# Two attention layers on eight cores: lagging products of the last stage in pieces of 512 columns

## The edit

A key tile had four pieces of lagging products, each with 256 columns (half a bank) for both halves of the partitions, one in every second slot. Now it has two pieces, each with the 512 columns of a bank, one in every fourth slot. Each group of four tiles still has a gap of three more slots before its last pieces: the last two of sixteen, and now the last one of eight. The count that VectorE waits for at the end follows. `PIECES` also sets the counts on which ScalarE and GpSimd wait before they write a kept buffer again, and `FILL_AFTER` sets where, in the first eight tiles, the small products stand that only keep TensorE busy (`WARM_AFTER`).

```diff
-    PIECES = [(k, c) for k in range(OWN_BLOCKS) for c in range(2)]
-    PW1 = BANK // 2
+    PIECES = [(k, 0) for k in range(OWN_BLOCKS)]
+    PW1 = BANK
...
             elif pieces < GT1 * len(PIECES):
                 at = ready + (GROUPS[i + 1].stop - tiles.stop) * NJ * n // pieces
             else:
-                at = ready + 2 * n + 3 * (n >= 14)
+                at = ready + 4 * n + 3 * (n >= 7)
             if at < T * NJ:
                 FILL_AFTER[divmod(at, NJ)] = (tiles.start + n // len(PIECES), n % len(PIECES))
...
             def add_own(k):
-                dve.wait_ge(fill_mm, len(PIECES) * (T - 1) + 2 * (k + 1))
+                dve.wait_ge(fill_mm, len(PIECES) * (T - 1) + k + 1)
```

## The program it belongs to

```python
def layer0(x, Wg, bg, Wt, bt, Wp, bp, Wo, bo):
    xf = x.reshape(b, c, n)
    g, theta, phi = proj(Wg, bg), proj(Wt, bt), proj(Wp, bp)      # 32 channels
    att = softmax(einsum('bcn,bcm->bnm', theta, phi), axis=-1)
    y = einsum('bnm,bcm->bcn', att, g)
    return einsum('bcn,oc->bon', y, Wo) + bo + x

def layer1(x, Wq, bq, Wk, bk, Wv, bv):
    q = einsum('dc,bcn->bnd', Wq, xf) + bq                        # 8 channels
    k = einsum('dc,bcn->bdn', Wk, xf) + bk
    v = einsum('dc,bcn->bdn', Wv, xf) + bv                        # 64 channels
    attn = softmax(einsum('bnd,bdm->bnm', q, k), axis=-2)
    return einsum('bcm,bnm->bcn', v, attn) + x
```

## Baseline

| what | us |
|---|---|
| time, median of 3 runs | 1869.33 (1866.7 to 1885.1) |
| time of the profiled execution | 1877.52 |
| its span, slowest core | 1875.7 |
| spans of its eight cores | 1862.1 to 1875.7 |
| PE busy | 1750.5 (93%) |
| DVE busy | 1805.0 (96%) |
| ACT busy | 1732.4 (92%) |
| POOL busy | 393.2 (21%) |

### Its profile

How to read it: one execution, slowest core, us unless ns; L and a number is a source line. 1 busy time by engine, 2 the same in 40 slices (tenths; PEclk the granted TensorE clock), 3 DMA queues, 4 the chain that set the end, 5 groups by cost and what they waited for, 6 DMA issues and landing times.

```text
span 1875.7 us, 26421 instructions; the slowest of 8 cores (1862.1 to 1875.7 us)
## 1 busy us (share of the span) xinstructions
PE 1750.5 (93%) x9486; PEld 901.8 (48%) x9486; DVE 1805.0 (96%) x1911; ACT 1732.4 (92%) x2403; POOL 393.2 (21%) x569
## 2 busy tenths in 40 slices
PE   9999999999999999999999988888888888888888
PEld 6677666665444444444444444433333333333333
DVE  6889999998999999999999989999999999999998
ACT  7888888889999999999999969999999999999997
POOL 3373221002222122222222221101111010101111
PEclk8888999999999999999999999999999999999999
DMA  5000000003444244442443440000000000000000
GB/s 112 1 1 1 1 1 2 1 1 56 71 71 70 52 69 69 67 71 53 69 71 64 65 93 1 1 1 1 0 1 1 1 1 1 1 1 1 1 1 13
DMA packets 45307, 54.19 MB, mean 29 GB/s; under 512 B 4168, under 2 KB 43352, under 8 KB 45176
## 3 DMA queue, kind: packets, MB, share of 16 engines
q0 software_dynamic: 29328, 40.71, 13.3%
q1 hardware_dynamic: 15848, 11.79, 3.0%
HBM read 2.87 MB, written 0.59 MB: 2 GB/s over the span
## 4 chain that ended last, share of the span: by engine, by line
PE 56%; ACT 29%; issue 8%; DVE 7%; POOL 0%; ACTq 0%; DVEq 0%; POOLq 0%
ACT ps L872 19%; PE ps L471 18%; PE ps L543 17%; PE ps L552 15%; DVE negm L970 4%; ACT p_third L872 4%; ACT p_late L872 3%; PE ps L516 2%; ACT p_early L872 1%; DVE psum_p L957 1%; PE ps L658 1%; PE ps L711 1%; DVE absd L919 1%; ACT p L809 1%; PE ps L690 1%
## 5 line engine op out<-in xcount | busy, mean ns | idle before, releaser
L970 DVE TENSOR_REDUCE negm<-ps 128x1 f32<-128x1024 f32 x648 | 740.9, 1216 | 11.9 <-PE ps L658 11.3
L658 PE MATMUL ps<-qs,th 128*128 128x512 f32 x1296 | 475.0, 448 | 103.5 <-ACT ps L872 62.6
L872 ACT ACTIVATE ps<-ps,negm 128x1024 f32<-128x1024 f32 x432 | 470.1, 1088 | 1.4 <-DVE negm L970 0.9
L809 ACT ACTIVATE p<-ps 128x1024 f32<-128x1024 f32 x432 | 411.3, 1027 | 25.3 <-PE ps L543 22.8
L957 DVE TENSOR_TENSOR psum_p<-p,psum_p 128x1536 f32<-128x1536 f32 (+1 forms) x286 | 429.8, 1555 | 4.1 <-ACT p L809 4.1
L919 DVE CUSTOM_DVE_ANT_1 absd<-ps,absd 128x920 f32<-128x920 f32 (+1 forms) x360 | 380.2, 1115 | 27.5 <-PE ps L471 25.4
L471 PE MATMUL ps<-psd,th 128*128 128x460 f32 (+3 forms) x1440 | 386.9, 413 | 2.5 <-DVE part L919 1.7
L543 PE MATMUL ps<-th,ph 98*128 98x512 f32 x1296 | 363.1, 415 | 2.0 <-DVE part L919 1.4
L658 PEld LDWEIGHTS ps<-qs,th 128*128 128x128 f32 x1296 | 193.6, 188 | 356.1 <-ACT ps L872 222.1
L757 ACT ACTIVATE absd<-ps 128x920 f32<-128x920 f32 (+1 forms) x360 | 328.2, 940 | 29.3 <-PE ps L471 14.6
L471 PEld LDWEIGHTS ps<-psd,th 128*128 128x128 f32 (+1 forms) x1440 | 258.4, 199 | 125.8 <-DVE part L919 61.3
(11 more groups left out here) (109 smaller groups left out, 948.1 us busy)
## 6 DMA issues: line engine op xcount, KB each, us to landing
q<-p POOLq DMA_DIRECT2D x138, 192.0 KB, 3.0
q<-p_more POOLq DMA_DIRECT2D x69, 192.0 KB, 3.0
x_sb<-x SPq DMA_DIRECT2D x9, 256.0 KB, 6.2
qs<-warm SPq DMA_DIRECT2D x12, 144.0 KB, 2.4
th<-warm SPq DMA_DIRECT2D x1, 1152.0 KB, 14.9
psd<-warm SPq DMA_DIRECT2D x1, 1152.0 KB, 20.0
qs<-warm SPq DMA_DIRECT2D x1, 1152.0 KB, 8.4
qs<-qk SPq DMA_DIRECT2D x12, 96.0 KB, 2.2
```

What stands on the lines that cost most here:

```text
L658: mm = nc.tensor.matmul(buffer(r)[:, c, :], th[:, t * 128:(t + 1) * 128], qs[:, at:at + BANK], start=True, stop=True)
L809: nc.scalar.activation(p_pair(pair)[:, j * 2 * BANK:(j + 1) * 2 * BANK], ps[:, bank:bank + 2, :].rearrange("p a n -> p (a n)"), ACT.Exp).t ...
L872: nc.scalar.activation(to, scores, ACT.Exp, bias=negm[:, s, n, j:j + 1], accum_out=ssum[:, s, n, j:j + 1]).then_inc(t_exp, 1)
L970: nc.vector.tensor_reduce(negm[:, s, n, j:j + 1], buffer(r).rearrange("p a n -> p (a n)"), AX.X, ALU.max, negate=True).then_inc(t_max, 1)
```

## On the chip

New time over old: 1.040, so slower.

The changed kernel took 1944.3 us (median; the lowest run 1941.7 us) against 1868.0 us for the kernel before (median of four executions): the ratio is 1.040, with a 95% interval of 1.0375 to 1.043. It is slower by about 76 us, and so above the range of the forecast. In some executions the cores of one die had a lower clock and took up to 8% longer: the ratios leave these out, the medians don't, so where the two differ the ratio counts.

What follows compares the result with a forecast made beforehand. The prediction took the last stage to be bound by a closed ring of three score buffers through VectorE, ScalarE and TensorE. About 0.28 us for each of 144 pieces, 40 us on 1869 us, gave 1909 us, range 1879 to 1931 us.

Steps and rivals of the forecast that it cites:

- a closed ring: Last stage: scores, maximum, exponential, then the buffer is written again; TensorE has time to spare, but its order matters.
- 0.39 us if a part is fixed: Scores behind a joined piece: delayed about 0.58 us more, or 0.39 us if a third of 0.58 us is fixed.
- hidden by slack: Scores behind a piece end at 1406.44, the maximum starts near 1406.65: 0.21 us to spare, deducted from the delay.
- 0.28 us a piece: Wait of VectorE for each of 144 pieces, taken between 0.18 us and 0.37 us; 40 us in all.
- Three maxima that last 3.46 us together: VectorE behind a piece: three maxima take 3.46 us from 1405.50, so the second starts near 1406.65.
- an average slot of 1.163 us: Last stage: a stretch of 600 us holds 516 maxima, so a slot lasts 1.163 us; VectorE idles 6.8 us in the stretch.
- the ring can't win the wait back: ScalarE in the last stage: the exponential has only 0.05 us of slack and runs without gaps, so waits stay.
- a flush is a precedent: Last stage: a flush's 16 short products hold TensorE 1.09 us, and maxima wait 0.47 us at each of 14 flushes.
- nothing else costs time: Outside the ring: table, load and transfer times elsewhere don't change; no size was added for them.
- fewer instructions might make a joined piece so much cheaper: Joined piece, rival: next scores at most 0.21 us later, hidden by slack; time stays 1869 us; within 1% chance 0.13.

## Review

### Why the prediction was wrong

The direction and the mechanism held: the kernel got slower by a wait of VectorE for scores that a longer piece delays, and ScalarE behind it. The size was missed: 40 us were forecast, and about 76 us came. The main cause is that joined pieces hold TensorE for 1.01 us instead of 0.58 us, and that all of these 0.43 us land on a closed circle of four slots: a maximum, its exponential, the scores that wait for the buffer this frees, the piece behind them, the next scores, and their maximum. It took 4.53 us, and takes 4.96 us. With products of zeros added that held the clock at full speed, the last stage took 63 us longer than before the change, near 0.43 us times 144 pieces, 62 us; without them it took 72 us longer, and the 10 us between are the cost of short falls of TensorE's clock. A kernel with holds of 1.00 us, nothing added and no such falls agrees: 65 us longer. The last 4 us of the 76 are not resolved.

- That the stage is a closed ring in which the order on TensorE counts, not its load: right. TensorE's busy time in 600 us fell from 510 to 453 us on the same core, and the stage became 72 us longer.
- That a piece of twice the columns delays the next scores by up to 0.58 us more, or by 0.39 us if a part is fixed: the truth, 0.43 us, is near the second. The fixed part is 0.15 us, from 0.58, 0.69, 0.79 and 1.01 us for 256, 320, 384 and 512 columns.
- That 0.21 us of this are hidden by slack, leaving 0.28 us a piece: **this is the step that failed**. There is no slack in the steady part. Pieces that hold TensorE 0.11, 0.21 and 0.43 us longer made the period of four slots 0.11, 0.21 and 0.43 us longer. Had the sum used 0.43 us without a deduction, it would have been 62 us instead of 40 us. The reason is that the circle with a hold of 0.58 us takes 4.53 us, as long as ScalarE needs for four exponentials at its own pace of 1.13 us: whatever is added to the hold is added to the period.
- How the false slack arose. Three maxima that last 3.46 us together were taken to start 1.153 us apart. But a maximum lasts 1.19 to 1.22 us and overlaps its follower, so the starts are closer, 1.13 us in the steady part. The second of the three starts at 1406.61 and not near 1406.65, which is 0.04 of the 0.21 us:

```profile
1406.61 1.21 DVE L970 TENSOR_REDUCE negm<-ps 128x1 f32<-128x1024 f32 x1
```

So the scores that ended at 1406.44 were 0.17 us ahead of it. That gap belongs to the place: the piece that was read stands just behind a flush and the sums of a group. Behind the next piece of the kernel before, in the steady part, the scores end at 1409.96, and their maximum starts at 1410.00 (core 0):

```profile
1408.64 0.65 PE L690 MATMUL ps<-p_early,vw 128*64 128x256 f32 x4
1409.23 0.73 PE L658 MATMUL ps<-qs,th 128*128 128x512 f32 x2
1410.25 0.73 PE L658 MATMUL ps<-qs,th 128*128 128x512 f32 x2 [0.29 <-ACT ps L872]
```

```profile
1410.00 1.22 DVE L970 TENSOR_REDUCE negm<-ps 128x1 f32<-128x1024 f32 x1
```

The 0.04 us between them are the way from one engine to the other; after the change a maximum that waits for its scores starts 0.03 us behind them. The gap ahead of the maximum in a slot without a piece, 0.16 us here (scores to 1410.98, maximum from 1411.14), is no reserve either: the piece behind these scores uses it up.

- That an average slot of 1.163 us is the pace: misleading, though the sum didn't hang on it. The steady slot is 1.133 us; a group of 36 takes 41.98 us, which is 1.2 us more than 36 such slots, as a flush stands in each.
- That the ring can't win the wait back: right. Once in four slots VectorE idles 0.34 us, and the rest of the 0.43 us is the overlap that its maxima lose.
- That a flush is a precedent, as the maxima wait 0.47 us at each of its holds of 1.09 us: it was near the 0.43 us that a piece costs, nearer than the 0.28 us taken. But a flush has a slot and a buffer of its own, so the nearness shows nothing of the circle.
- That nothing else costs time: the sum had no term for TensorE's clock, and this is the second step that failed, by about 10 us. With the pieces in one slot of four, there are stretches of four to six slots with scores alone, and TensorE's granted clock fell to 0.50 at their ends, 10 to 12 times on each core up to the last five tiles. A flush at half clock takes 1.97 us instead of 1.09 us. With small products of zeros in the free slots, the clock stayed at 1.00 and the stage was 10 us shorter. With half of the lagging products left out, the clock fell in a kernel whose ring didn't stall, so its fall is a cost of its own and no symptom. The Trainium skill, "TensorE: Matmul & The Clock Gate", Part 1, says that the clock gate has two levels and follows how busy TensorE has been; the rows agree, with 1.00 and 0.50 in this stage, falls behind stretches of scores alone, and none where products of zeros filled them.
- That fewer instructions might make a joined piece so much cheaper that nothing is lost: ruled out. Eight instructions of 256 columns in one slot hold TensorE for 1.01 us, like four of 512, and the kernel took 1946.1 us.

What stays open: why the clock falls at some flushes and not at others. The falls shift from group to group, and no run isolates what decides it. The busy time of TensorE alone doesn't: with half of each piece left out it was 452 us of 600, as after the change (453 us), and a core had 3 to 5 falls instead of 10 to 12.

### What to carry to other kernels

In a ring of buffers, add up the path that leads from an event through the other engines back to the same engine, with the work that stands between in program order, before calling any gap slack; a gap of one engine says nothing if the circle has none. In this ring small pieces of background work were better than large ones, even where the larger ones need fewer instructions, and the length of one hold decided, not the number: pieces of 1.0 us in every second slot gave a period of 4.95 us, in every fourth slot 4.96 us. A test with two or three sizes of the piece tells at once whether there is room. When work is gathered into fewer slots, look at what is left of TensorE's load in the others, as its clock may fall there.

### What the runs showed of the hardware

- The two halves of a lagging product, 64 output rows each, run side by side if they are issued one behind the other. Two instructions of 512 columns for one half took 1.07 us, four for both halves 1.08 us (the trace shows each lagging product as two instructions). Issued in slots of their own, the halves cost TensorE twice the time.
- A piece of fp32 products for both halves held the next scores off for 0.15 us and 0.43 us for each 256 columns, and its 512 columns for 1.01 us whether they came in instructions of 256 or of 512 columns.
- More work kept the clock up: adding products of zeros to a kernel whose TensorE was waiting made its last stage 10 us shorter (836 us against 845 us), with a granted clock of 1.00 where it had been 0.97 over 600 us.
